# Graph network kernel: edge groups of two columns instead of four, another order of the stores and loads on SyncE, and the counts of a tile loaded in two halves

**Trace summary.** The page is one execution under the profiler, slowest core; times in us unless marked ns, Lnnn a source line. Parts: engine busy times, 40 slices in busy tenths (PEclk is TensorE's granted clock), DMA queues, the critical chain, the costliest instruction groups (busy, mean ns, idle before and its releaser), DMA issues. The chain is left out here.

```text
span 3463.7 us, 72225 instructions
## 1 busy us (share of the span) xinstructions
PE 3034.8 (88%) x24802; PEld 2390.4 (69%) x24802; DVE 2354.1 (68%) x6951; ACT 1951.4 (56%) x3918; POOL 2176.8 (63%) x1979
## 2 busy tenths in 40 slices
PE   2360899999947999999999989989999999999985
PEld 2120466666636888888888877767888888888875
DVE  9798344343426888888888854218888888888856
ACT  0120444444426777787877731227777787777734
POOL 2788888888006777777777720007777777777734
PEclk9995999999978999999999999999999999999987
DMA  9544776666379999998999841239999999999951
GB/s 371 81 82 94 148 133 118 125 121 123 97 171 167 166 166 166 175 167 166 168 165 168 154 98 24 48 73 171 165 165 166 169 173 165 164 164 171 153 121 59
DMA packets 1294527, 497.26 MB, mean 144 GB/s; under 512 B 1236806, under 2 KB 1262431, under 8 KB 1285974
## 3 DMA queue, kind: packets, MB, share of 16 engines
q1 hardware_dynamic: 1153262, 460.73, 67.5%
q0 software_dynamic: 133120, 0.80, 4.1%
q10 hardware_dynamic: 7788, 31.21, 2.7%
HBM read 154.06 MB, written 80.99 MB: 68 GB/s over the span
## 5 line engine op out<-in xcount | busy, mean ns | idle before, releaser
L1377 DVE CUSTOM_DVE_ANT_0 prob<-s_ps,mask 125x500 f32<-125x500 f32 x1600 | 1058.3, 673 | 307.6 <-PE s_ps L1224 231.1
L1146 POOL TENSOR_TENSOR staged<-prob,staged 125x500 f16<-125x500 f32 x960 | 1064.5, 1115 | 155.1 <-ACT staged L1140 85.8
L1314 ACT ACTIVATE prob<-prob,neg_max 125x1000 f32<-125x1000 f32 (+1 forms) x960 | 954.7, 994 | 120.7 <-DVE scrap L1383 118.3
L1224 PE MATMUL s_ps<-keys,queries 128*125 128x500 f16 x3200 | 947.2, 378 | 43.0 <-DMA values<-v_heads 25.4
L444 POOL DMA_INDIRECT counts<-count,cell x320 | 678.6, 2121 | 182.9 <-issue 106.8
L1255 PEld LDWEIGHTS o_ps<-values,across 125*125 125x125 f16 x7680 | 592.4, 139 | 223.1 <-issue 49.9
L1255 PE MATMUL o_ps<-values,across 125*125 125x128 f16 x7680 | 608.0, 222 | 60.6 <-DMA across<-staged 60.1
L1140 POOL CAST staged<-prob 125x500 f16<-125x500 f32 x640 | 385.5, 602 | 419.4 <-ACT prob L1314 259.1
L1390 DVE TENSOR_TENSOR p_lo<-t_ps,p_hi 125x500 f16<-125x500 f32 x640 | 431.6, 674 | 95.7 <-ACT p_hi L1324 95.0
L1235 PE MATMUL t_ps<-identity,prob 125*125 125x125 f32 x2560 | 413.2, 284 | 3.5 <-ACT agg L1334 2.9
L1324 ACT CAST p_hi<-t_ps 125x500 f16<-125x500 f32 x640 | 361.1, 564 | 87.4 <-PE t_ps L1235 87.0
(11 more groups left out here) (153 smaller groups left out, 3544.2 us busy)
## 6 DMA issues: line engine op xcount, KB each, us to landing
mask<-bias_rows SPq DMA_DIRECT2D x200, 218.8 KB
counts<-xt ACTq DMA_DIRECT2D x8, 3054.0 KB, 37.3
parts<-counts SPq DMA_DIRECT2D x20, 1093.8 KB
bias_rows<-edge_bias SPq DMA_DIRECT2D x20, 1093.8 KB
queries<-q_tiles SPq DMA_DIRECT2D x80, 250.0 KB, 3.9
pair_row<-pair_flat SPq DMA_DIRECT2D x40, 437.5 KB
across<-staged SPq DMA_TRANSPOSE x960, 3.3
q_tiles<-q_both SPq DMA_DIRECT2D x80, 125.0 KB, 3.1
```

The costliest lines, as they stand in the source:

```text
L1146: engine.tensor_tensor(here[0:P, BPC:2 * BPC, 0:P], prob[u % PROBS][:, k * KC:(k + 1) * KC].rearrange("p (s c) -> p s c", s=BPC), here[0:P ...
L1224: mm = pe.matmul(s_ps[n % SB][:, 0:KC], lhsT=queries[b][:, h, part, :], rhs=keys[:, h, c * KC:(c + 1) * KC], start=(part == 0), stop=(part ...
L1314: act.activation(here, here, ACT.Exp, bias=neg_max[u % 4][:, :], accum_out=sums[u // H % 2][:, u % H, piece:piece + 1]).then_inc(exped, 1)
L1377: dve.tensor_tensor_reduce(out=prob[u % PROBS][:, at], in0=s_ps[n % SB][:, 0:KC], in1=bias[b][:, at], scale=1.0, scalar=MASKED, op0=ALU.ad ...
```

**Timings so far.**

| what | us |
|---|---|
| time, median of 3 runs | 3460.18 (3458.36 to 3462.82) |
| the profiled execution, its own time | 3465.55 |
| its span in the profile | 3463.7 |

**Reference program.**

```python
deg = jnp.maximum(jax.ops.segment_sum(jnp.ones(dst.shape), dst, num_segments=2500), 1.0)
norm = (deg ** -0.5)[:, None]
hw  = norm * (relu(layernorm(x)) @ W0)
agg = jax.ops.segment_sum(hw[src], dst, num_segments=2500)
x   = x + relu(agg * norm + b0)
h   = relu(layernorm(x))
for l in range(2):                       # transformer over the same edges
    scores = einsum('ehd,ehd->eh', q[dst], k[src])
    w      = softmax of scores over the edges of each dst
    h      = batchnorm(h + segment_sum(w * v[src], dst) @ Wo.T + bo)
    h      = batchnorm(h + relu(h @ W1.T + b1) @ W2.T + b2)
out = x + layernorm(h)
```

**Change tried.** The groups have two columns (250 edges) instead of four (500); a block of tallies stays at eight columns, now of four groups. In the loop of SyncE over the tiles, the wait for a tile's groups and the load of its counts move from the first place to the last. The counts come in one pair of loads for each half of the table.

```diff
-GC = 4
+GC = 2
 NG = NCOL // GC
 GE = GC * EP
-PER_ROW = 2
+PER_ROW = 4
 NB = NG // PER_ROW
 BC = PER_ROW * GC
@@ SyncE, second part
                 for t in range(NT + 3):
-                    if t < NT:
-                        last_group = sp.value_load(needed_i[0:1, t:t + 1], min_val=1, max_val=NG)
-                        sp.wait_ge(groups_landed, last_group)
-                        if t >= 2:
-                            sp.wait_ge(merged, NKC * (t - 1))
-                        load_rows(sp, parts[t % 2][:, :], counts_rows[t * P:(t + 1) * P, :], parts_loaded[t % 2])
                     if 0 <= t - 2 < NT:
                         store_bias(t - 2)
...
                         load_x(t + 1)
+                    if t < NT:
+                        last_group = sp.value_load(needed_i[0:1, t:t + 1], min_val=1, max_val=NG)
+                        sp.wait_ge(groups_landed, last_group)
+                        if t >= 2:
+                            sp.wait_ge(merged, NKC * (t - 1))
+                        for side in range(SIDES):
+                            at = slice(side * N, (side + 1) * N)
+                            load_rows(sp, parts[t % 2][:, at], counts_rows[t * P:(t + 1) * P, at], parts_loaded[t % 2])
@@ VectorE
                 def merge(t):
                     b = t % 2
-                    dve.wait_ge(parts_loaded[b], BOTH * (t // 2 + 1))
+                    dve.wait_ge(parts_loaded[b], SIDES * BOTH * (t // 2 + 1))
```

**Estimate beforehand.** The last tally bounds the tiles' start, then GpSimd's indirect DMAs bound their end: up to 66 us earlier, capped near 55 us, less 25 us for smaller groups, net about 30 us; 3430 us predicted, range 3400 to 3458 us.

**Effect.** The edit hardly moved the run time (-0.41%).

The changed kernel takes 3442.08 us (median of 18 runs, 3432.29 to 3455.22) against 3458.44 us for the kernel before (18 runs beside them). The ratio is 0.9959, with a 95% interval from 0.9946 to 0.9971: 16 us faster, about half of what was forecast, and clear of the noise. The profiled execution took 3440.1 us with a span of 3438.3 us.

What follows compares the result with a forecast made beforehand.

Steps and rivals of the forecast that it cites:

- The tally keeps some 0.4 of its 0.73 us: Tallies before the tiles: 250 edges instead of 500 save 0.3 us on 280 tallies, so tiles start up to 66 us earlier.
- Then the scatters set the end: End of the tiles: GpSimd issues as many indirect DMAs, so last counts come no sooner than 868 us plus some 8 us.
- the floor it took: GpSimd's indirect DMAs still end near 868 us, which caps the gain near 55 us.
- Half the cover costs 25 us: GpSimd's scatters: two issues (4.6 us) instead of four (9.2 us) hide a group's landing, costing 25 us in all.
- The 10 us for the start-up and the first bulk loads: Added waiting of GpSimd's scatters in these two places with half the cover, estimated at 10 us more.
- The 1 us a tile: Added waiting of GpSimd's scatters during the tiles, from loads and bias stores, about 1 us a tile.
- The new order on SyncE and the two pieces are worth little: SyncE's loop over the tiles: reordering and split count loads bring little, since counts still arrive before their merge.
- The way to the other side: Bulk transfers delay each second group 1.5 us; 160 groups lose 120 us, kernel about 3525 us; chance of slower 0.11.
- bursts delay a landing: Scatters' landings: waits of 15.0 us in the start-up and 3.6 us under the first bulk loads were taken to show it.

**Why the prediction was right in its frame and wrong in its size.**

The measured outcome, 3458.4 to 3442.1 us, has one main cause on either side. The shorter tallies let the tiles start 71 us earlier; the halved cover of the scatters makes the last counts come 37 us later, and the tiles catch up with them. What remains is the 16 us by which the last merge comes earlier (916.5 instead of 932.9 us).

- *The tally keeps some 0.4 of its 0.73 us, and the tiles start up to 66 us earlier.* Right in the outcome: the first merge came at 287.3 instead of 358.7 us, 71 us earlier. The sum behind it met this in part by luck: it took 0.3 us off 280 tallies and called that "over 70", though it makes 84; a tally took 0.475 us, and 0.26 us off 280 of them is 72. That nothing is left of the gain without the shorter tallies was shown by taking them back: with tallies over 500 edges and everything else of the change left, the kernel took 3469.0 us, 1.0011 of before.
- *Then the scatters set the end, with about 8 us from the last of them to the last merge.* Right: the last scatter ended at 905.1 us and the last tile's merge began at 914.1 us. But the floor it took, scatters that end near 868 us and so a gain of 55 us at most, was not firm: with the short tallies and scatters in groups of four they ended at 854.9 us, and the gain was 64 us (3462.8 to 3398.4 us).
- *Half the cover costs 25 us.* A group of two columns leaves two issues instead of four to hide the landing of the group before it, and this was priced at 10 us in the start-up and under the first bulk loads and 1 us a tile. This is the first step that failed, and the term of the sum that was mis-sized. The last scatter came 37 us later, which is 12 of the 14 us by which the gain of 16 us fell short of 30. Behind the 37 us stand 62.5 us of added idle time on GpSimd, less the 25.6 us that its indirect DMAs became shorter in sum. The prediction had not seen that shortening; without it the loss would have been more than the 55 us at which it capped the gain, so that the kernel became faster at all, as forecast, is in part luck. That the cover is the cause was shown by giving it back: with scatters in groups of four and the same short tallies, the kernel took 3398.4 us (0.9803), with 15.0 us of waits in place of 83.7 and 187.7 us of idle time in place of 245.4. That kernel leaves out the adding up of equal edges between the halves of a group and adds half of each group 50 rows away, with as many scatters of the same size. The 10 us for the start-up and the first bulk loads were near: 20.2 and 10.9 us of waits came there, in place of idle times of 15.0 and 3.6. (The profile puts the 15.0 us down to no wait; by the program it can only be a landing, as the cells of the next group were ready at 93 us and its first scatter started at 107.6 us.) The 1 us a tile was not near: between 305 and 640 us, where no tile waits for counts, the scatters waited 28.4 us in some eleven tiles, 2.6 us each, and once the tiles wait, the load of the counts and the store of the bias leave back to back and the scatters stop for about 5 us a tile, which delays the next counts in turn.
- *The new order on SyncE and the two pieces are worth little, as counts still arrive before their merge.* This step failed outright. Six merges waited, 73.3 us in all. The price of nothing for the order and the pieces rested on counts that are always there in time. With the smaller groups alone, in the old order and with the counts loaded in one piece, the kernel took 3487.9 us, 0.7% slower than before; with the new order added 3455.1 us (0.9992), and only with the halves too 3442.1 us (0.9959). The reasoning held only while tiles start late: the order and the halves on top of groups of four gave 1.0004. It judged them on the old schedule, and the short tallies had made another one.
- *The way to the other side: bulk transfers hold up each second group by 1.5 us, 120 us in all, and the kernel takes about 3525 us.* It did not come with the whole change; with the groups alone the waits reached 126.7 us and the kernel, at 3487.9 us, was 0.7% slower.

That bursts delay a landing stood in the prediction; that the size of a burst's packets sets by how much did not. In seven microseconds of a burst with the counts in one piece, rows of 10 KB, 195 packets of scatters passed; with the counts in halves 452 did. With counts and bias in quarters, the same bytes in smaller packets, 1239 passed, the kernel took 3412.9 us (0.9853) and the waits fell from 83.7 to 54.7 us. How much of this gain comes from the longer time that SyncE takes to issue the quarters is not shown.

**What to carry to other kernels.**

When a change makes a later stage start sooner, work out the schedule again under the bound that takes over, and price every other edit on that schedule: what cost nothing before, here SyncE's order and the size of a load, can then be worth more than the gain (1.1% against 0.4%). Where small transfers whose landing is waited for share the engines with bulk ones, count their packets inside a burst; cutting the bulk rows into shorter pieces gave more here than the change itself (another 29 us on top of its 16). A producer that waits for its own transfers to land needs enough issues in between to cover a landing inside a burst, and not only one beside an idle queue: with two issues in between the scatters sat idle 245.4 us here, with four 187.7.

**What the runs showed of the hardware.**

Beside a full bulk queue, the more packets of another queue passed the smaller the bulk queue's packets were. In seven microseconds of a burst, with 2.0 to 2.2 MB on SyncE's queue each time, 195 packets of scatters passed beside 231 with the counts in one piece, 452 beside 403 with halves, and 1239 beside 990 with quarters. With the counts in one piece the turns were nearly one for one late in the burst, 176 and 168 packets between 848 and 851 us. Yet a queue of small packets can also stand still for microseconds beside a full one: earlier in that burst, between 843 and 847 us, 109 packets of 10 KB went through SyncE's queue and the scatters' queue moved nothing, although scatters had been issued at 840.7, 843.0 and 845.3 us. Why is not shown.

The indirect DMAs of GpSimd take a time that depends on what VectorE runs beside them: while tallies ran, their median was 2335 ns with tallies of 500 edges (120 to 342 us of the kernel before) and 2063 ns with tallies of 250 (120 to 270 us of the changed kernel), against 1986 ns elsewhere. With tallies of 500 edges put back into the changed kernel it was 2336 ns again (120 to 342 us). The Trainium skill, SBUF — State Buffer, section "SBUF: two separate sides", says that VectorE and GpSimd share a pair of ports, and that an instruction of VectorE with two inputs in SBUF, as a tally has, can hold it for its whole length against a GpSimd instruction that reads SBUF, where the cells of the indirect DMAs stand. Shorter instructions would then block for less time, and the medians agree with that in direction, though no run here shows the ports themselves.
